# Sorted edges of a four-layer graph network: buckets of destinations begin at multiples of 128 slots instead of 512

## What was changed

Buckets now begin at multiples of P = 128 slots. The slots then fill 832 tiles, or 208 groups of four tiles, where there were 226 groups; a group may hold tiles of up to four buckets. The message and relation passes run over these 208 groups: they load four bucket numbers for each group, keep a PSUM region for each tile, and add four times to the output. The slot order within a group changes too: a tile is now 128 successive slots, so the load of a group's rows reads 4 x 128 pieces of 148 bytes where it read 128 pieces of 592 bytes. The attention passes still run over 226 groups with one bucket each: before pass 2, tables are computed that say at which tile each such group starts, and ScalarE copies the scalars of each group together (three copies a group), 18 groups before its loop of pass 2 and 208 in it. The comparison that found the buckets of groups leaves the first stage and is done, with one more product and one more reduction, ahead of pass 2; the first stage now finds the buckets of the 832 tiles.

```diff
-NGT = -(-NG // SLOTS4) * SLOTS4
-NSLOT = NGT * S
+TILE_GROUPS = -(-((EDGES + NT * (P - 1)) // P) // (G * SLOTS4)) * SLOTS4
+TILES = TILE_GROUPS * G
+TILES_KEPT = TILES + SLOTS4 * G
+NSLOT = TILES_KEPT * P
+SIZES = [TILE_GROUPS, TILE_GROUPS, NG, NG]
...
+        def tile_buckets_of(engine, g):
+            v = nc.values_load_multi_w_load_instructions(
+                tile_bucket[0:1, ds(g.k * G, G)], engines=[engine], min_val=0, max_val=NT - 1,
...
-            rv = t_edge1.rearrange("(g p j) f -> g p (j f)", p=P, j=G)
+            rv = t_edge1.rearrange("(g j p) f -> g p j f", p=P, j=G)
...
-                sp.dma_start(rows[:, g.ring, :], rv[ds(g.k, 1), :, :].rearrange("a p f -> p (a f)"))\
+                sp.dma_start(rows[:, g.ring, :].rearrange("p (j f) -> p j f", f=RF),
+                             rv[ds(g.k, 1), :, :, :].rearrange("a p j f -> p (a j) f"))\
...
             def hidden(g):
-                b = bucket_of(pe, q, g)
+                b = tile_buckets_of(mybir.EngineType.PE, g)
...
-                        mm(o, OHT[:, g.ring, tile(j)], node3[:, ds(b * (3 * D) + part_ * D, D)],
+                        mm(o, OHT[:, g.ring, tile(j)], node3[:, ds(b[j] * (3 * D) + part_ * D, D)],
...
-                        last = mm(banks(6 + g.par)[:, 0:D + 1], OH[:, g.ring, j, :], hid[:, g.par, j, part_, :],
-                                  start=(j + part_ == 0), stop=(j == G - 1 and part_ == 2))
+                        last = mm(banks(6 + g.par)[:, j * (D + 1):(j + 1) * (D + 1)], OH[:, g.ring, j, :],
+                                  hid[:, g.par, j, part_, :], start=(part_ == 0), stop=(part_ == 2))
...
-                    last = mm(banks(6 + g.par)[:, 0:D], OHW[:, g.ring, tile(j)], xg[:, g.ring, j, VAL:VAL + D],
-                              start=(j == 0), stop=(j == G - 1))
+                    last = mm(banks(6 + g.par)[:, j * D:(j + 1) * D], OHW[:, g.ring, tile(j)],
+                              xg[:, g.ring, j, VAL:VAL + D], start=True, stop=True)
...
+            def regroup(k):
+                t = act.value_load(bucket[0][0:1, ds(k, 1)], min_val=0, max_val=TILES)
+                A(group_src[:, ds(k * G, G)], meta1[:, ds(t, G), M_SRC], ACT.Copy)
+                A(group_a[:, ds(k * G, G)], meta1[:, ds(t, G), M_A], ACT.Copy)
+                A(group_lo[:, ds(k * G, G)], wide_lo[:, ds(t, G)], ACT.Identity, bias=bucket_shift[:, ds(k, 1)])\
+                    .then_inc(s_regroup, 1)
+            for k in range(TILE_GROUPS, NG):
+                regroup(k)
+
+            def step(at):
+                prepare_next(passes[2], at(2))
+                if at(0):
+                    regroup(at(0).k)
+            sweep(act, TILE_GROUPS, step)
...
             def add_sums(q, g, width):
-                b = bucket_of(dve, q, g)
+                b = tile_buckets_of(mybir.EngineType.DVE, g)
                 wait_done(dve, q.sum, g)
-                wait_done(dve, q.acc, g, back=1)
-                o = OUT[:, ds(b * NV, width)]
-                V.tensor_tensor(o, o, banks(6 + g.par)[:, 0:width], ALU.add).then_inc(q.acc.sem, 1)
+                for j in range(G):
+                    if not (g.static and g.k + q.acc.base + j == 0):
+                        dve.wait_ge(q.acc.sem, g.k * G + (q.acc.base + j))
+                    o = OUT[:, ds(b[j] * NV, width)]
+                    V.tensor_tensor(o, o, banks(6 + g.par)[:, j * width:(j + 1) * width], ALU.add).then_inc(q.acc.sem, 1)
...
+            group_tables()
+            sweep(dve, q2.n, step)
...
+            dve.wait_ge(s_regroup, NG)
```

More of the change, by code:

```diff
@@ L45 @@
 LAST_ROUNDS = ELAST // RC
-assert ELAST % RC == 0 and EP * EC - EDGES <= NSLOT - NG * S
+assert ELAST % RC == 0 and EP * EC - EDGES <= NSLOT - TILES * P
 R0 = 2
@@ L162, in gnn_kernel @@
         pos = sb("pos", [EP, EC])
-        rel_i = sb("rel_i", [EP, EC], i32)
+        tile_bucket = sb("tile_bucket", [P, TILES], i32)
+        rel_i = tile_bucket[0:EP, 0:EC]
         cnt = sb("cnt", [EP, NT])
@@ L168, in gnn_kernel @@
         zrow = sb("zrow", [P, NT])
-        cmp = big[:, 0:NG * (NT - 1)]
-        bucket_f = big[:, NG * (NT - 1):NG * NT]
+        cmp = sort_b[:, 0:NG * (NT - 1)]
         cap = [sb(f"cap{i}", [P, NG]) for i in range(2)]
         gnum_i = cap[0].bitcast(i32)
+        bucket_shift = cap[0]
+        TC = -(-TILES // P)
+        tile_cmp, tile_num, tile_at = (big[:, a:a + n] for a, n in ((5200, TC * (NT - 1)), (5368, TC), (5375, TC)))
+        tile_diag = big[:, 5400:5400 + TC * P]
         bucket = [sb(f"bucket{i}", [1, NG], i32) for i in range(2)]
@@ L202, in gnn_kernel @@
         MF = RF - FW
-        meta1 = sort_a[:, 0:NGT * G * MF].rearrange("p (e f) -> p e f", f=MF)
+        meta1 = sort_a[:, 0:TILES_KEPT * MF].rearrange("p (e f) -> p e f", f=MF)
+        wide_lo = lo_s[:, 0:TILES_KEPT]
+        group_lo = lo_d[:, 0:NG * G]
+        bucket_f, base_f = (lo_d[:, a:a + NG] for a in (1000, 1240))
+        group_src = big[:, 2048:2048 + NG * G].bitcast(i32)
+        group_a = big[:, 4850:4850 + NG * G]
         gidx = sb("gidx", [P, SLOTS4, G], i32)
@@ L272, in gnn_kernel @@
                                               "weights_ready", "group_summed", "sums_added")}
-        s_bkt = sem("buckets_ready")
+        s_tile = sem("tile_buckets_found"), sem("tile_buckets_on_pe"), sem("tile_buckets_copied")
+        s_relf = sem("relations_converted")
+        s_group = sem("group_tables_ready")
+        s_regroup = sem("group_scalars_copied")
         s_fillt = sem("fill_tile_ready")
@@ L283, in gnn_kernel, with __init__ @@
         class Count:
-            def __init__(self, s, base):
-                self.sem, self.base = s, base
+            def __init__(self, s, base, n, per=1):
+                self.sem, self.base, self.n, self.per = s, base, n, per
+        s_tadd = sem("tile_sums_added")
         ALL = {n: sem(n) for n in ("idx_written", "onehot_written", "group_summed", "sums_added")}
@@ L306, in __init__ @@
                 self.turn = i - 1
[L307 to L310, removed]
+                self.n, before = SIZES[self.turn], sum(SIZES[:self.turn])
+                self.idx = Count(ALL["idx_written"], before, self.n)
+                self.oh = Count(ALL["onehot_written"], before, self.n)
+                self.sum = Count(ALL["group_summed"], before, self.n)
+                if attention is None:
+                    self.acc = Count(s_tadd, before * G, self.n, G)
+                else:
+                    self.acc = Count(ALL["sums_added"], attention * NG, NG)
                 if attention is not None:
@@ L314, in __init__ @@
                      self.rg, self.less, self.w, self.fade, self.ohw) = (
-                        Count(s, attention * NG) for s in ATT.values())
+                        Count(s, attention * NG, NG) for s in ATT.values())
                     self.K = NV
@@ L320, in __init__ @@
                      self.mid, self.lo, self.f_hi, self.f_rest, self.f_mid, self.f_lo) = (
-                        Count(s, 0) for s in MSG.values())
-                self.meta = meta1
+                        Count(s, 0, TILE_GROUPS) for s in MSG.values())
                 self.key = 1
-                self.m_idx = (0, M_SRC, M_REL, M_SRC, M_SRC)[i]
-                self.m_lo = M_LO
         passes = [None, Pass(1, None), Pass(2, None), Pass(3, 0), Pass(4, 1)]
         class Cells:
-            onehots, dots, counts, exps, weights, sum, acc = (Count(s, 0) for s in CELL.values())
+            onehots, dots, counts, exps, weights, sum, acc = (Count(s, 0, NC) for s in CELL.values())
         def pair(name):
@@ L366, in __init__, with sweep @@
                 self.static = isinstance(k, int)
-        def sweep(e, step):
+        def sweep(e, n, step):
             def peeled(t):
                 step(lambda off: Group(t + off, (t + off) % SLOTS4, (t + off) // SLOTS4)
-                     if 0 <= t + off < NG else None)
+                     if 0 <= t + off < n else None)
             for t in range(-2, SLOTS4):
                 peeled(t)
-            with e.Fori(1, NG // SLOTS4 - 1) as q:
+            with e.Fori(1, n // SLOTS4 - 1) as q:
                 for c in range(SLOTS4):
                     step(lambda off: Group(q * SLOTS4 + (c + off), c + off, q))
-            for t in range((NG // SLOTS4 - 1) * SLOTS4, NG + 3):
+            for t in range((n // SLOTS4 - 1) * SLOTS4, n + 3):
                 peeled(t)
@@ L402, in wait_done @@
                 return
-            e.wait_ge(count.sem, g.k + (count.base + 1 - back))
+            e.wait_ge(count.sem, g.k * count.per + (count.base + count.per * (1 - back)))
         def wait_ring(e, sems, passed, g, n):
-            before = passed * len(range(g.ring, NG, SLOTS4))
+            before = sum(len(range(g.ring, size, SLOTS4)) for size in SIZES[:passed])
             e.wait_ge(sems[g.ring], g.uses * (16 * n) + (before + 1) * 16 * n)
@@ L411, in bucket_of @@
```

(65 more changed lines are left out.)

33 lines of the change are left out of this document (16 added, 17 removed).

## The computation

```python
x = _layernorm(x + _L0_gnn_ref(x, src, dst, 3125))         # softmax over cosines of edges, summed by src
x = _layernorm(x + _L1_gnn_ref(x, edge_index, attr, ...))  # message pass:
#   h = relu([x[src], x[dst], attr] @ W1.T + b1); agg = segment_sum(h @ W2.T + b2, dst); then a GRU cell
x = _layernorm(x + _L2_gnn_ref(x, W, edge_weight, src, dst, etype))  # relation pass:
#   XW = einsum('nf,rfo->rno', X, W); Y = segment_sum(XW[etype, src] * A[:, None], dst)
x = _layernorm(x + _L3_gnn_ref(x, edge_index, edge_weight1, ...))    # two attention passes:
#   score = sum(q[dst] * k) / sqrt(d); softmax over the edges of each dst; out = segment_sum(alpha * v, dst)
```

## The kernel as it stood

| | |
|---|---|
| median of 3 executions | 6771.95 us (6771.18 to 6787.91) |
| profiled execution, its own time | 6777.65 us |
| its span in the profile | 6775.8 us |
| busy share | PE 68%, VectorE 62%, GpSimd 64%, ScalarE 30% |
| chain that ended last, by engine | PE 32%, GpSimd 26%, issue 22%, VectorE 9%, DMA 9% |

### Its profile

The page is one execution under the profiler, slowest core; times in us unless marked ns, Lnnn a source line. Parts: engine busy times, 40 slices in busy tenths (PEclk is TensorE's granted clock), DMA queues, the critical chain, the costliest instruction groups (busy, mean ns, idle before and its releaser), DMA issues.

```text
span 6775.8 us, 157146 instructions
## 1 busy us (share of the span) xinstructions
PE 4627.5 (68%) x39560; PEld 3995.5 (59%) x39561; DVE 4229.6 (62%) x12415; ACT 2000.8 (30%) x6858; POOL 4342.4 (64%) x4442
## 2 busy tenths in 40 slices
PE   2116989998955556556333333488888878888887
PEld 1116878887855555455333333377777767777776
DVE  7997777777755555553222222377777757777776
ACT  0001222222233333333000000144444434444443
POOL 0003666666667777772777777577777757777774
PEclk9756676667665555656555555555555555555555
DMA  3000000000012222223111111311111121111112
GB/s 124 0 0 13 21 21 21 21 22 21 21 37 41 40 41 41 40 40 49 26 27 26 26 26 26 25 26 26 26 26 26 26 23 26 26 26 26 26 26 22
DMA packets 245240, 195.83 MB, mean 29 GB/s; under 512 B 117815, under 2 KB 180463, under 8 KB 245162
## 3 DMA queue, kind: packets, MB, share of 16 engines
q0 software_dynamic: 141632, 134.12, 13.3%
q1 hardware_dynamic: 103530, 60.73, 3.3%
HBM read 152.12 MB, written 42.43 MB: 29 GB/s over the span
## 4 chain that ended last, share of the span: by engine, by line
PE 32%; POOL 26%; issue 22%; DVE 9%; DMA 9%; ACT 1%; POOLq 0%; ACTq 0%; DVEq 0%; SPq 0%
POOL xg L498 26%; PE PS L751 9%; DMA xg<-conv_nodes,gidx 6%; PE PS L651 4%; PE PS L734 3%; PE PS L642 2%; PE PS L743 2%; PE PS L736 2%; PE PS L735 2%; DVE qT_all L1268 2%; DVE qT_all L1269 2%; DMA xg<-relation_nodes,gidx 2%; PE PS L632 1%; PE PS L674 1%; PE PS L855 1%
## 5 line engine op out<-in xcount | busy, mean ns | idle before, releaser
L498 POOL DMA_INDIRECT xg<-conv_nodes,gidx x1808 | 1731.3, 958 | 652.3 <-issue 474.3
L481 POOL DMA_INDIRECT edges_by_destination<-row,slot_i x810 | 869.2, 1073 | 1042.3 <-ACT slot_i L918 818.3
L498 POOL DMA_INDIRECT xg<-relation_nodes,gidx x904 | 853.4, 944 | 389.2 <-issue 262.7
L498 POOL DMA_INDIRECT xg<-source_part,gidx x904 | 882.5, 976 | 291.1 <-issue 272.1
L855 PE MATMUL PS<-xg,sort_b 128*128 128x64 f32 x1808 | 441.4, 426 | 705.9 <-DMA xg<-relation_nodes,gidx 695.1
L651 PE MATMUL PS<-xg,sort_b 128*128 128x66 f32 x3616 | 880.2, 425 | 3.9 <-DVE sort_b L1651 3.4
L855 PEld LDWEIGHTS PS<-xg,sort_b 128*128 128x128 f32 x1808 | 402.7, 328 | 746.1 <-issue 671.7
L651 PEld LDWEIGHTS PS<-xg,sort_b 128*128 128x128 f32 x3616 | 809.0, 329 | 48.7 <-issue 38.1
L1569 DVE TENSOR_TENSOR OUT<-OUT,PS 128x65 f32 (+1 forms) x452 | 100.4, 222 | 952.3 <-PE PS L855 856.9
L751 PE MATMUL PS<-qT_all,xg 128*128 x3024 | 621.0, 373 | 80.8 <-issue 80.0
L798 PE MATMUL PS<-node,sort_b 128*128 x2712 | 309.3, 231 | 494.6 <-ACT fT L1047 494.6
(11 more groups left out here) (315 smaller groups left out, 10355.3 us busy)
## 6 DMA issues: line engine op xcount, KB each, us to landing
xg<-conv_nodes,gidx POOLq DMA_INDIRECT x1808
edges_by_destination<-feat SPq DMA_DIRECT2D x1, 16872.0 KB, 52.1
rows<-edges_by_destination SPq DMA_DIRECT2D x226, 74.0 KB
xg<-source_part,gidx POOLq DMA_INDIRECT x904
xg<-relation_nodes,gidx POOLq DMA_INDIRECT x904
edges_by_destination<-row,slot_i POOLq DMA_INDIRECT x810
attr_in<-in_attr_dram SPq DMA_DIRECT2D x162, 79.4 KB
relation_nodes<-big SPq DMA_DIRECT2D x25, 256.0 KB, 4.1
```

The source lines that it names most:

```text
L481: pool.indirect_dma_start(out=t_edge1[:, :], in_=row1[:, j, c * RF:(c + 1) * RF], in_offset=None, out_offset=bass.IndirectOffsetOnAxis(ap= ...
L498: pool.indirect_dma_start(out=xg[:, g.ring, j, cols], out_offset=None, in_=table[:, :], in_offset=bass.IndirectOffsetOnAxis(ap=gidx[:, g.r ...
```

## Forecast, written ahead of the run

The prediction took GpSimd's gathers to pace passes 1 and 2, with TensorE, VectorE and ScalarE busy 57% or less. It summed 6772 - 184 - 10 + 5 + 12 = 6595 us, range 6565 to 6665 us.

## Measured

The edit saved 3.3% of the run time.

The changed kernel takes 6555.31 us (median of 4 executions, 6546.39 to 6563.38) against 6776.62 us for the kernel before in the same comparison: 221 us less, ratio 0.9671 with a 95% interval of 0.9652 to 0.969.

A forecast was written before the change was run, and what follows sets the result against it.

The forecast's parts named there:

- 144 gathers fewer at 1.295 and 1.265 us each, 184 us: Passes 1 and 2: each loses 18 groups, so 72 gathers, at GpSimd's pace; 184 us less in all.
- Three more additions and register loads on VectorE: Pass 1: about 1.2 us more a group on VectorE, fitting into its 2.03 us of idle time.
- The way to the other side: Pass 1: 148-byte row loads or VectorE's chain set 6.2 us a group; kernel about 6800 us; chance of slower 0.03.
- The first stage, 10 us less: First stage: loses a comparison and a reduction of about 5400 elements, an estimated 10 us on VectorE.
- Tables and early regrouping ahead of pass 2: Ahead of pass 2: tables fall where VectorE waits, 18 regroupings behind four groups with written indices; charged 5 us.
- Small pieces of the row load: Pass 1: four times the pieces raise the DMA share from 0.23 to 0.4; 12 us charged for slower gathers.
- The attention passes keep their 226 groups and should keep their time: Passes 3 and 4: group count stays at 226, so no change of time was expected.

## Afterwards

### Why the prediction was right in its main term and its range missed

The main cause of the gain of 221 us is what the prediction named: passes 1 and 2 run at the pace at which GpSimd issues gathers, and each has 72 fewer. In the profile after, the gathers of pass 2 start every 1.248 us, as they did before (1.249 us), and with 16 empty groups more in each of the two passes (128 gathers, to spread rows) they took 161 us longer, 1.26 us a gather. The 144 gathers that the change removed are worth 180 us at that pace; the prediction had 184.

Point by point:

- 144 gathers fewer at 1.295 and 1.265 us each, 184 us: right in its mechanism, 4 us high. The prices were lengths of windows divided by counts, with the start and the drain of each pass in them; from first to last gather it is 1.249 us in pass 2. The two passes are 191 us shorter from first to last gather. Pass 1 alone is 101 us shorter, some 9 us more than 72 gathers at its pace, and in it the gathers of over 1.0 us fell from 125 to 64, with 30 and 19 us beyond 0.94 us each; why they did is not shown.
- Three more additions and register loads on VectorE, which were said to fit into its idle time with little to spare: right. VectorE's wait for a gather ahead of the source addition fell from 1.96 to 1.01 us a group on average over pass 1 (from 2.03 to 1.06 in the groups that were looked at), and GpSimd did not wait for it. The way to the other side, by which row loads or VectorE take over the pace of pass 1 at 6.2 us a group, did not come: by the window of the pass it is 5.13 us (1067 / 208).
- The first stage, 10 us less: 8.0 us. The comparison and the reduction that moved take 5.8 us each, and the search for the buckets of tiles that took their place 2.0 us.
- Tables and early regrouping ahead of pass 2, charged with 5 us: nothing. The tables are computed from 3049.6 to 3078.5 us, while the relation table is made, and from the new node features to the first gather of pass 2 it is 42.7 us with them as without them. GpSimd had no wait in pass 2: no two of its gathers start over 1.5 us apart.
- Small pieces of the row load, charged with 12 us of slower gathers and an estimated DMA share of 0.4: too high. The share is 0.24. With spread rows for empty slots and large pieces put back, pass 1 took 1048.7 us; with small pieces it took 1051.9 to 1058.3 us in four runs, so the pieces cost 3 to 10 us at most, and the runs with small pieces differ among themselves by 6. The packets are nearly four times as many, but each takes 0.096 x 1600 us / 10368 = 15 ns where a large one takes 0.061 x 1600 / 2745 = 36 ns. The Trainium skill (DMA: Bandwidth & Descriptors, "Why small descriptors are slow (HBM only)") tells of a fixed overhead for each packet; the trace agrees in kind, since a quarter of the bytes takes 0.42 of the time. Here this time lies on engines that are busy for a quarter of the pass.
- "The attention passes keep their 226 groups and should keep their time": this is the step that failed. In the profiles they are 19 us shorter (6.4 and 12.9 us). The step took a group's price for a constant and did not ask which rows the empty slots read. They read row 0, all of them, and such gathers are slow: with every gather of the relation pass set to row 0, a packet took 0.75 us instead of 0.09, and the pass 1.63 us a gather instead of 1.25. In the kernel before, 12587 empty slots did this at the ends of 25 buckets and of every pass; after the change 3371 are left in the table, and the last six groups of each attention pass read row 0 as before. Giving them spread rows, and nothing else, made the kernel before 68 us faster (ratio 0.9897, 0.9881 to 0.9914), with its attention passes 26.5 us shorter in the profile; the same edit made the changed kernel 29 us faster. Between kernels of the old and the new layout that both name spread rows the difference is 187 us, so what the change took of that cost without being meant to is 221 - 187 = 35 us by the medians.

The miss of the forecast, 40 us, adds up from these: 35 us that the sum did not have, up to 17 us of charges for what cost nothing or less, and 6 us the other way, by which the gathers and the first stage were put too high. These are 46 us; 5 us of the rest is the kernel before, 6772 us in the forecast and 6776.62 us in this comparison. Without any charge the forecast would have been 6595 - 17 = 6578 us, still in its range; the missing term took the time out of it. The 35 us are known only to some 20, as each ratio's interval is 11 to 13 us wide to either side. They are also a remainder and no measurement by themselves: that 180, 8 and 35 come near to the measured 221 says no more than that 188 is near 187. That they have the right sign and size rests on the two kernels with spread rows and on the 19 us in the attention passes.

What stays open: freeing the last groups of the attention passes of the repeated row as well shortened the two stretches behind them by 18 us in the profile and did not show in the median of the whole. And two executions differ by up to 10 us in a stretch of the same work ahead of pass 2, by the clock that TensorE is granted there (42.7 us at 0.70, 53.2 us at 0.53).

### What to carry to other kernels

Where one engine's issue paces a pass, the number of its instructions times its pace is the price, and work on engines that idle inside that pace is free until it fills the idle time: read that idle time beside the waiting instruction, as the 2 us a group here. Ask what padding does, not only how much there is: padding that all points at one row of DRAM was dearer here than real work. Look at the ends of passes and at periodic long instructions, where averages over a pass hide it; four lines of code that name other rows gave 68 us in the kernel before.

### What the runs showed of the hardware

A gather of 128 rows of 256 bytes costs GpSimd 0.94 us and 0.30 us of issue in the median of every run, also when all its rows are the same. The DMA engines' part depends on the rows: 0.09 us a packet for random rows, 0.75 us when all rows are the same. A few different rows, repeated in turn through the empty slots, were enough to take this away: with 19 of them 259 packets took 14.1% of the engines' time in 10 us at the end of pass 3, as random rows do, and with 16 of them, in the kernel with 224 groups, 483 packets took 10.6% in 20 us (from 5415).

A load of such packets on the DMA queue shows in late landings, in longer drains behind a pass, and in the end in waits for the indices of a ring buffer that isn't free yet. The gathers of 1.4 instead of 0.94 us on GpSimd are less direct. In pass 3 before, the DMA share is 0.44 in group 18, and the long gathers follow in groups 19 and 20, where the share is 0.13 and 0.11 and VectorE, which had waited, is busy for 5.2 of 5.5 us. In pass 2 the share in group 18 is 0.45 as well, and no gather is longer than 1.06 us. Groups 18 and 19 of pass 3 and group 18 of pass 2, before:

```profile
4463.93:4468.92 4.99, 2.36 (x18) 2.08 (x17) 2.07 (x10) 1.44 (x5) 3.77 (x5) 0.50 0.44 28
4468.92:4474.39 5.47, 5.42 (x52) 4.54 (x53) 5.18 (x19) 2.87 (x11) 4.25 (x5) 0.50 0.13 24
3295.67:3300.66 4.99, 1.32 (x6) 1.33 (x7) 0.00 (x0) 0.00 (x0) 3.77 (x5) 0.50 0.45 29
```

So the long gathers come behind such a load where other engines then catch up; what stretches them is not shown, and some come without it, as 40 to 125 in pass 1 of every run.
